# Fetching some gathered rows with single-row transfers from the scalar and sync queues in a relational graph kernel

## The edit

The last 16 tiles of the first relational layer and the last 32 of the second are no longer gathered by GpSimd. Each is instead fetched as 128 transfers of one row (256 bytes), with the row number read from the index tile into a register: 8 and 28 tiles by the scalar engine, in code that is written out for all 128 partitions, and 8 and 4 by the sync engine, which spreads its transfers between its confirmations of GpSimd's tiles. The last 32 tiles of each layer lie in slots of their own behind the ring, in the space of `x2w`, where the node rows are written later. The sync engine counts them after all of GpSimd's tiles, first its own and then the scalar engine's.

```diff
--- before.py
+++ after.py
@@ -51,10 +51,14 @@
 NK1 = 208
 NI1 = GB * NK1
 PIECES = NI1 // 4
+ACT_TILES = (8, 28)
+SP_TILES = (8, 4)
+POOL_TILES = [NT1 - ACT_TILES[l] - SP_TILES[l] for l in range(2)]
+ROW_SLOTS = NT1 - min(POOL_TILES)
 EPS = 1e-5
 assert 2 * TH * TC == (R + 1) * D and NB % 2 and NK % GU == 0 and NT % WIN == 0
 assert NI >= -(-E // P) + NW - 1 and NT >= NI - NW + 1
-assert NT1 % U == 0 and NT1 >= -(-E // P) and NI1 == NT1 + NB - 1 and NI1 == CB
+assert NT1 % U == 0 and all(n % U == 0 for n in POOL_TILES) and NT1 >= -(-E // P) and NI1 == NT1 + NB - 1 and NI1 == CB
 
 
 def passes(eng, n):
@@ -121,7 +125,8 @@
 
         cst = sb("cst", [P, C_T], F32)
         xh = sb("xh", [P, 2 * NB * D], F32)
-        x2w = sb("x2w", [P, NB * RW], F32)
+        both_rings = sb("rings", [P, RB * RW + NB * RW], F32)
+        ring, x2w = both_rings[:, 0:RB * RW], both_rings[:, RB * RW:(RB + NB) * RW]
         rowplan = sb("rowplan", [P, NI + 256], I32)
         wbuf = sb("wbuf", [P, (R + 1) * D], F32)
         xr = sb("xr", [P, P], F32)
@@ -130,7 +135,6 @@
         smalli = sb("smalli", [P, 4, NB + 1], I32)
         tick = sb("tick", [1, 4], F32)
         stat = sb("stat", [P, 4, 2 * NG], F32)
-        ring = sb("ring", [P, RB * RW], F32)
         ohr = sb("ohr", [P, U, P], F32)
         wm = sb("wm", [P, 4, D], F32)
         wa = sb("wa", [D, 2 * H], F32)
@@ -335,7 +339,33 @@
         slot = [sem(f"slot_dma{k}") for k in range(U)]
         weighed = [sem(f"groups_weighed{l}") for l in range(2)]
         groups_summed = [sem(f"groups_summed{l}") for l in range(2)]
-        GATHERED = [l * (NT1 // U) for l in range(3)]
+        GATHERED = [0, POOL_TILES[0] // U, sum(POOL_TILES) // U]
+        act_rows = [sem(f"act_rows{k}") for k in range(8)]
+        sp_rows = [sem(f"sp_rows{k}") for k in range(8)]
+        HAND_TILES = NT1 - ROW_SLOTS
+
+        def slot_of(t):
+            return t % RB * D if t < HAND_TILES else RB * RW + (t - HAND_TILES) * D
+
+        def fetch_row(eng, l, p, first, n, rows, k, landed):
+            at = slot_of(first + k)
+            eng.dma_start(both_rings[p:p + 1, at:at + D], table[bass.ds(rows[k], 1), :]).then_inc(landed[k % 8], 16)
+
+        def rows_of(eng, p, first, n):
+            return nc.values_load_multi_w_load_instructions(
+                idx1[p:p + 1, first:first + n], engines=[eng.engine], min_val=0, max_val=NB * P * R - 1,
+                skip_runtime_bounds_check_because="source below N times R plus kind below R + 1, as the sort has packed them")[1]
+
+        def fetch_rows(act, l):
+            first, n = NT1 - ACT_TILES[l], ACT_TILES[l]
+            for p in range(P):
+                rows = rows_of(act, p, first, n)
+                for k in range(n):
+                    fetch_row(act, l, p, first, n, rows, k, act_rows)
+
+        def rows_landed(sp, l, tiles, landed):
+            for k in range(8):
+                sp.wait_ge(landed[k], 16 * P * sum(len(range(k, tiles[j], 8)) for j in range(l + 1)))
 
 
         rows_in = sem("rows_in")
@@ -506,7 +536,7 @@
             return BEFORE + m + m // 2
 
         def gather_messages(pool, l):
-            for n in range(NT1 // GB):
+            for n in range(POOL_TILES[l] // GB):
 
                 wait(pool, tiles_in[l], (n + 1) * GB - U)
                 if n == RB // GB:
@@ -515,11 +545,11 @@
                     need = nc.values_load_multi_w_load_instructions(
                         at_need1[0:1, n - RB // GB:n - RB // GB + 1], engines=[pool.engine], min_val=1, max_val=NK1)[1]
                     pool.wait_ge(groups_summed[l], need[0])
-                wait(pool, pool_ticks, l * (NT1 // GB) + n)
+                wait(pool, pool_ticks, l * (POOL_TILES[0] // GB) + n)
                 nc.gpsimd.tensor_tensor(tick[:, 0:1], tick[:, 1:2], tick[:, 2:3], ALU.add).then_inc(pool_ticks, 1)
                 for t in range(n * GB, n * GB + GB):
                     nc.gpsimd.indirect_dma_start(
-                        ring[:, t % RB * D:t % RB * D + D], None, table, bass.IndirectOffsetOnAxis(ap=idx1[:, t:t + 1], axis=0),
+                        both_rings[:, slot_of(t):slot_of(t) + D], None, table, bass.IndirectOffsetOnAxis(ap=idx1[:, t:t + 1], axis=0),
                     ).then_inc(slot[t % U], 16)
 
         def confirm_tiles(sp, l, n):
@@ -528,6 +558,29 @@
                 for k in range(U):
 
                     sp.wait_ge(slot[k], i * 16 + 16 * (GATHERED[l] + 1)).then_inc(tiles_in[l], 1)
+
+        def confirm_and_fetch(sp, l):
+            first, n, begin = POOL_TILES[l], SP_TILES[l], 128
+            todo = [(p, k) for p in range(P) for k in range(n)]
+            done = 0
+            for t in range(POOL_TILES[l]):
+                sp.wait_ge(slot[t % U], 16 * (t // U + GATHERED[l] + 1)).then_inc(tiles_in[l], 1)
+                if t == begin:
+                    sp.wait_ge(piece_plan_ready, 1)
+                    wait_table(sp, l)
+                while done < len(todo) and t >= begin and done * (POOL_TILES[l] - 64 - begin) < len(todo) * (t - begin):
+                    p, k = todo[done]
+                    if k == 0:
+                        rows = rows_of(sp, p, first, n)
+                    fetch_row(sp, l, p, first, n, rows, k, sp_rows)
+                    done += 1
+            assert done == len(todo)
+            rows_landed(sp, l, SP_TILES, sp_rows)
+            for _ in range(n):
+                sp.wait_ge(slot[0], 16).then_inc(tiles_in[l], 1)
+            rows_landed(sp, l, ACT_TILES, act_rows)
+            for _ in range(ACT_TILES[l]):
+                sp.wait_ge(slot[0], 16).then_inc(tiles_in[l], 1)
 
         def weigh_group(dve, l, j, h):
             wait(dve, groups_summed[l], j - 1)
@@ -538,13 +591,13 @@
 
         def sum_group(pe, l, j, h):
             bins = batch_values(pe, at_bin1, j, (NB - 1) * D)
-            slots = batch_values(pe, at_slot1, j, (RB - 1) * D)
+            slots = batch_values(pe, at_slot1, j, slot_of(NT1 - 1))
             landed = nc.values_load_multi_w_load_instructions(
                 at_landed1[0:1, bass.ds(j, 1)], engines=[pe.engine], min_val=1, max_val=NT1)[1]
             wait(pe, weighed[l], j + 1)
             pe.wait_ge(tiles_in[l], landed[0])
             for k in range(GB):
-                ins = pe.matmul(ps[:, bass.ds(bins[k], D)], ohr[:, h * GB + k, :], ring[:, bass.ds(slots[k], D)],
+                ins = pe.matmul(ps[:, bass.ds(bins[k], D)], ohr[:, h * GB + k, :], both_rings[:, bass.ds(slots[k], D)],
                                 start=False, stop=False, skip_group_check=True)
             ins.then_inc(groups_summed[l], 1)
 
@@ -626,11 +679,11 @@
             for q in range(2):
                 sp.dma_start(w4[q][:, 0:R, :], W2.rearrange("r d h -> d r h")).then_inc(weights2_loaded, 16)
                 sp.dma_start(w4[q][:, R, :], Wl2).then_inc(weights2_loaded, 16)
-            confirm_tiles(sp, 0, NT1)
+            confirm_and_fetch(sp, 0)
             sp.wait_ge(groups_summed[0], NK1)
             sp.dma_start(step_no, consts[:, C_T:C_T + NI]).then_inc(steps_loaded, 16)
             store_table(sp, 1)
-            confirm_tiles(sp, 1, NT1)
+            confirm_and_fetch(sp, 1)
 
             sp.wait_ge(alpha_copied, 2)
             sp.dma_start(node_rows.rearrange("(p b) f -> p b f", b=NB), x2).then_inc(node_rows_stored, 16)
@@ -975,7 +1028,15 @@
                 link(V.scalar_tensor_tensor(tiles, tile_no[:, cols], 1.0, counted(c), ALU.add, ALU.subtract))
                 V.tensor_scalar(piece_bin[c % 2], counted(c), float(P), None, ALU.mult)
                 V.tensor_scalar(at_bin1[:, cols], counted(c)[0:1, :], float(D), -float(D), ALU.mult, ALU.add)
-                V.tensor_scalar(at_slot1[:, cols], tiles[64:65, :], RB - 1, 6, ALU.bitwise_and, ALU.logical_shift_left)
+                link(V.tensor_scalar(at_slot1[:, cols], tiles[64:65, :], RB - 1, 6, ALU.bitwise_and, ALU.logical_shift_left))
+                if c == 3:
+                    late = small.rearrange("p k b -> p (k b)")[64:65, 0:PIECES]
+                    for n in sorted({HAND_TILES, up(HAND_TILES, RB)}):
+                        if n < NT1:
+                            dve.wait_ge(v, links[0])
+                            link(V.tensor_scalar(late, tiles[64:65, :], n - 0.5,
+                                                 float(RB * D if n > HAND_TILES else slot_of(n) - n % RB * D), ALU.is_ge, ALU.mult))
+                            link(V.tensor_tensor(at_slot1[:, cols], at_slot1[:, cols], late, ALU.add))
                 V.tensor_scalar(at_landed1[:, c * PIECES // GB:(c + 1) * PIECES // GB], tiles[64:65, GB - 1:PIECES:GB], 1.0, None, ALU.add)
                 for h in holding1(c):
                     wait(dve, piece_choice_used, made - 3)
@@ -1282,6 +1343,9 @@
                 take_blocks(act, m, 1)
             act.wait_ge(first_nodes_ready, 2)
             act.dma_start(first_nodes.rearrange("a (q h) -> q (a h)", q=P), first_ends).then_inc(first_nodes_stored, 16)
```

(7 more changed lines are left out.)

## The computation

```python
def _rgcn_layer(x, src, dst, edge_type, W, Wl):
    n = x.shape[0]
    r = W.shape[0]
    xw = jnp.einsum('nd,rdh->rnh', x, W)
    msg = xw[edge_type, src]
    key = dst.astype(jnp.int32) * r + edge_type
    cnt = jax.ops.segment_sum(jnp.ones(key.shape, x.dtype), key, num_segments=n * r)
    norm = 1.0 / jnp.maximum(cnt[key], 1.0)
    agg = jax.ops.segment_sum(msg * norm[:, None], dst, num_segments=n)
    out = agg + x @ Wl
    return jax.nn.relu(out)
...
    h = _rgcn_layer(x, src, dst, edge_type, W1, Wl1)
    h = _rgcn_layer(h, src, dst, edge_type, W2, Wl2)
...
    x = _layernorm(x + _L0_gnn_ref(x, src, dst, edge_type_65, L0_gnn_W1, L0_gnn_Wl1, L0_gnn_W2, L0_gnn_Wl2), axis=-1)
    x = _layernorm(x + _L1_gnn_ref(x, edge_index_t, L1_gnn_W, L1_gnn_a, L1_gnn_merge_kernel), axis=-1)
```

## The kernel as it stood

| | |
|---|---|
| time, median of 3 | 7295.26 us (7289.98 to 7295.66) |
| profiled execution | 7303.75 us |
| its span | 7301.9 us, 90292 instructions |
| GpSimd (POOL) busy | 4878.0 us, 67% |
| TensorE (PE) busy | 3635.5 us, 50% |
| VectorE (DVE) busy | 3276.1 us, 45% |
| ScalarE (ACT) busy | 896.8 us, 12% |
| chain that ended last | POOL 41%, issue 20%, DMA 17%, DVE 10%, PE 7% |

### Its profile

One profiled execution on the slowest core, in us unless ns is written; L12 is line 12 of the kernel. 1 busy time (PEld: TensorE's weight loads), 2 busy tenths in 40 slices (PEclk: granted clock), 3 DMA queues, 4 the chain that ended last, 5 costly groups with the idle time before them and its releaser, 6 DMA issues.

```text
span 7301.9 us, 90292 instructions
## 1 busy us (share of the span) xinstructions
PE 3635.5 (50%) x18699; PEld 3125.8 (43%) x18700; DVE 3276.1 (45%) x10468; ACT 896.8 (12%) x2064; POOL 4878.0 (67%) x5477
## 2 busy tenths in 40 slices
PE   7763444434333359433333333334656555556555
PEld 4433333333333345333333333334555555555555
DVE  7995444555322224322222222223666666666665
ACT  5540000000000026100000000000111111111113
POOL 0018777777777740577777777776777777777770
PEclk8775555555555569655555555555555555555556
DMA  7451111111111139311111111113111111111121
GB/s 251 193 194 31 24 25 25 25 24 25 25 26 26 26 126 376 118 26 26 26 26 26 26 26 26 26 26 41 31 31 30 30 31 31 31 31 30 29 29 12
DMA packets 227457, 399.58 MB, mean 55 GB/s; under 512 B 120991, under 2 KB 122733, under 8 KB 201892
## 3 DMA queue, kind: packets, MB, share of 16 engines
q0 software_dynamic: 155648, 167.22, 13.0%
q1 hardware_dynamic: 70056, 224.30, 8.3%
q10 hardware_dynamic: 1404, 4.57, 0.2%
HBM read 183.24 MB, written 212.52 MB: 54 GB/s over the span
## 4 chain that ended last, share of the span: by engine, by line
POOL 41%; issue 20%; DMA 17%; DVE 10%; PE 7%; DVEq 3%; POOLq 2%; SPq 1%; ACT 0%; ACTq 0%
POOL ring L521 31%; DMA ring<-message_table,arena 12%; POOL ring L1530 10%; PE ps L429 4%; DMA ring<-node_rows,wbuf 4%; DVE arena L1197 2%; DVE arena L714 2%; DVE arena L715 2%; POOLq L515 1%; DVEq L573 1%; DVE ohr L1169 1%; DVE wbuf L1184 1%; DVEq L1174 1%; PE ps L1503 1%; DVEq L1197 1%
## 5 line engine op out<-in xcount | busy, mean ns | idle before, releaser
L521 POOL DMA_INDIRECT ring<-message_table,arena x3232 | 3177.2, 983 | 923.1 <-issue 765.4
L547 PE MATMUL ps<-ring,ohr 128*128 x6656 | 1526.9, 424 | 2550.1 <-SPq L530 2542.9
L547 PEld LDWEIGHTS ps<-ring,ohr 128*128 128x128 f32 x6656 | 1451.0, 331 | 2633.8 <-issue 2633.7
L535 DVE TENSOR_SCALAR ohr<-cst,arena 128x128 f32<-128x128 f32 x3328 | 901.6, 367 | 2836.8 <-PE ps L547 2836.5
L1530 POOL DMA_INDIRECT ring<-node_rows,wbuf x1632 | 1544.7, 946 | 465.8 <-issue 385.8
L1475 PE MATMUL ps<-ring,ohr 128*128 x4032 | 925.3, 421 | 80.2 <-DVE ohr L1169 80.2
L1475 PEld LDWEIGHTS ps<-ring,ohr 128*128 128x128 f32 x4032 | 879.1, 331 | 149.3 <-issue 149.3
L1197 DVE TENSOR_TENSOR arena<-arena,ps 128x65 f32 x2016 | 449.8, 223 | 507.3 <-issue 236.2
L1466 PE MATMUL ps<-identb,wbuf 128*16 128x128 bf16 x2016 | 257.1, 309 | 772.0 <-DVE wbuf L1161 772.0
L519 POOL TENSOR_TENSOR tick<-tick 1x1 f32<-1x1 f32 x404 | 96.6, 239 | 809.8 <-DMA message_table<-arena 802.8
L429 PE MATMUL ps<-wbuf,xrT 64*128 64x352 f32 x2352 | 557.9, 547 | 9.4 <-ACT arena L389 8.7
(11 more groups left out here) (232 smaller groups left out, 1772.4 us busy)
## 6 DMA issues: line engine op xcount, KB each, us to landing
message_table<-arena SPq DMA_DIRECT2D x58, 1056.0 KB, 4.6
message_table<-arena SPq DMA_DIRECT2D x58, 1024.0 KB, 4.6
ring<-message_table,arena POOLq DMA_INDIRECT x3232, 2.4
message_table<-x2w SPq DMA_DIRECT2D x40, 1056.0 KB, 4.7
ring<-node_rows,wbuf POOLq DMA_INDIRECT x1632, 2.5
message_table<-ohr SPq DMA_DIRECT2D x24, 1024.0 KB, 5.3
message_table<-x2w SPq DMA_DIRECT2D x16, 1024.0 KB, 3.9
wbuf<-in_L_gnn_W SPq DMA_DIRECT2D x4, 1040.0 KB, 10.3
```

Source lines behind the costliest of these rows:

```text
L521: nc.gpsimd.indirect_dma_start(ring[:, t % RB * D:t % RB * D + D], None, table, bass.IndirectOffsetOnAxis(ap=idx1[:, t:t + 1], axis=0),).t ...
L535: ins = nc.vector.tensor_scalar(ohr[:, h * GB + k, :], iota, rel[:, bass.ds(j * GB + k, 1)], weight[:, bass.ds(j * GB + k, 1)], ALU.is_equ ...
L547: ins = pe.matmul(ps[:, bass.ds(bins[k], D)], ohr[:, h * GB + k, :], ring[:, bass.ds(slots[k], D)], start=False, stop=False, skip_group_ch ...
```

## Forecast, written ahead of the run

GpSimd's stream of indirect transfers was taken to bound the two relational layers' gathers. 61 us off the path less 25 us of tails and sync's closing waits gave 36 us saved: 7,260 us, range 7,230 to 7,320 us.

## Measured

The kernel now needs 0.57% less time.

The changed kernel takes 7255.45 us (median of five, 7246.96 to 7258.9) against 7295.26 us before: 39.8 us less, ratio 0.9943, 95% interval 0.9932 to 0.9953. Its profiled execution took 7258.9 us, with a span of 7257.1 us; the lines that follow cut up this span.

A forecast was written before the change was run, and what follows sets the result against it.

The forecast's parts named there:

- GpSimd sets the pace, and 48 tiles fewer are worth 61 us: Gathers of both relational layers: GpSimd's indirect transfers bound them; 48 tiles fewer at 1.26 us take 61 us off the path.
- The row transfers run beside it for nothing: Both gathers: 1,024 + 3,584 row transfers on scalar, 1,024 + 512 on sync; GpSimd waits only for tiles eight back.
- Scalar just keeps up, at 0.34 us for the transfer plus 0.15 to 0.2 us for the row number and the address: Scalar's row transfers: those costs fit the 0.79 us a row available in the first gather and 0.56 us in the second.
- The feared way to slower: Second gather: at 0.675 us a row, scalar's 3,584 rows take 2,419 us against 2,040; kernel near 7,670 us; slower overall 0.22.
- Two and four groups of sums follow where one did, which at some 5 us a group adds 5 and 15 us: Gather ends: hand-fetched tiles are confirmed after GpSimd's, so more groups, some 4 to 5 us each, add 5 and 15 us.
- Sync's closing waits and counts add 5 us: Tail of the gathers: sync's closing waits and increments were to add about 5 us.

## Afterwards

### Why the prediction was right

The prediction was 7,260 us, a gain of 36 us, and the changed kernel took 7255.45 us against 7295.26 us. The main cause of the 39.8 us: GpSimd's stream of indirect transfers, 1.25 us a tile, bounds both gathers, and it has 48 tiles fewer. Between the profiles the two gathers shrank by 18.3 us (16 tiles) and 40.0 us (32 tiles), 58.3 us together, and the stretches behind GpSimd's last tile grew by 5.1 and 14.5 us. With no tile moved but the new arrangement of memory in place, the kernel took as long as before (7298.53 against 7298.44 us on one chip).

- *GpSimd sets the pace, and 48 tiles fewer are worth 61 us.* Right; 58.3 us were measured. It issued 891 instructions in the same 1000 us in both profiles, and a tile's instruction took 944 ns (median) in both. What is missing lies in the first gather, where 16 tiles brought 18.3 us and not 20, and that gather differs by some 5 us between profiles with the same number of tiles.
- *The row transfers run beside it for nothing.* Right. With all 6,144 of them left out the kernel took 7259.46 us, 39.0 us less than before, where the changed one gains 39.8 us; GpSimd's mean per tile was 985 ns without them and 986 ns with them. The Trainium skill, DMA: Bandwidth & Descriptors, section "SWDGE vs HWDGE vs iDMA", has it that transfers issued by scalar and sync get descriptors made in hardware while GpSimd's are made in software, and that both feed the same 16 DMA engines. The trace agrees as far as it goes: the row transfers' packets lie in two queues that it lists as hardware_dynamic and GpSimd's in one listed as software_dynamic, GpSimd's instructions did not lengthen, and the DMA engines were 15% busy. Its tiles landed 2.5 us after issue (median) with the transfers and without them.
- *Scalar just keeps up, at 0.34 us for the transfer plus 0.15 to 0.2 us for the row number and the address.* The rate was right, 0.479 us in the second gather and 0.535 us in the first, but partly by luck: the transfer was put too dear and the rest, for which no row of the kernel before stood, too cheap. In the trace the transfer takes 235 ns, two register instructions 37 and 29 ns, and a row's share of the load of row numbers is 2,044 / 28 = 73 ns in the second gather and 838 / 8 = 105 ns in the first. These make 374 and 406 ns; the rest, 105 and 129 ns a row, stands between the recorded instructions. "Just" was too narrow: scalar had 0.56 us a row to spend and ended 281 us ahead of GpSimd's last tile. The feared way to slower, a scalar engine that ends after GpSimd, exists all the same: with 40 tiles on scalar a row took 0.488 us and the kernel 7763.99 us, as TensorE sat idle for 516.8 us until the rows were in. At 0.479 us a row the 2,000 us of the second gather hold about 32 tiles, an estimate, which is four more than the change has on scalar.
- *Two and four groups of sums follow where one did, which at some 5 us a group adds 5 and 15 us.* The sizes were right, 5.1 and 14.5 us, and the path too, but the sizes by luck, since two errors cancel. Three and five groups follow, so that two and four came on top, and not one and three; in the first gather a group takes 3.6 us (three took 10.91 us), in the second 4.0 to 4.4 us from start to start, which makes 7.2 and 16.6 us. Of this 2.1 us come back in each gather, because GpSimd's last tile landed 2.5 us after its start, against 4.6 us before: the layer's last tiles, which land late when GpSimd fetches them, were fetched by hand. With the same number of tiles fetched by hand from number 1,536 on, so that GpSimd's own tiles come behind them, both tails fell back to 14.6 and 12.5 us (14.3 and 12.2 before the change) and the kernel took 7236.45 us.
- *Sync's closing waits and counts add 5 us.* Wrong: nothing shows. The groups of sums begin 2.8 us after the start of GpSimd's last tile, and with the row transfers and the waits for them left out it is 2.8 us too (4946.66 - 4943.88). The counting of the 32 tiles ends at 4951.4 us, under the first group, which runs until 4952.7 us. Without this term the forecast gain would have been 41 us and with it it was 36 us, where the stretches give 38.7 us.

One number must not be read as part of the gain: the profile of the changed kernel reaches its first gather 7.7 us earlier. Other executions with the same arrangement of memory reached it at 500.1 to 505.4 us, and the median with that arrangement and no tile moved shows no gain, within 0.1%. What makes this start differ was not looked into.

### What to carry to other kernels

Where one engine's issue rate bounds a gather, idle queues can take part of it row by row, even at 0.5 us a row against 1.25 us for 128. What counts is the idle engine's free time, here an estimated 32 tiles in 2,000 us, and well past that edge the loss is steep: 465.6 us with 40 tiles. Work out the rate with the register loads in it, not with the bare transfer. And put what is fetched aside ahead of the end of the order of consumption: 48 tiles gained 39.8 us as the last ones and 62.0 us when 48 or 64 of GpSimd's tiles still came behind them.

### What the runs showed of the hardware that was not expected

- Loading row numbers into registers is dear and grows with their count: on scalar one load took 838 ns (median) for 8 numbers, 1,562 ns for 20 and 2,044 ns for 28, and on sync 470 ns for 4 and 706 ns for 8. The Trainium skill, DMA: Bandwidth & Descriptors, section "Latency and other measured facts", gives such a load a floor of about 600 ns; sync's loads of four numbers were below it here, and the measurement decides. Many numbers to a load still pay: per row it is 105 ns with 8 and 73 ns with 28 on scalar.
- A single-row transfer of 256 bytes adds two packets to its queue. The queues' packets (queue, kind: packets, MB, share of 16 engines) were 70,056 and 1,404 before; after:

```profile
q1 hardware_dynamic: 73128, 224.70, 8.4%
q10 hardware_dynamic: 10620, 5.77, 0.3%
```

  That is 3,072 and 9,216 more, twice sync's 1,536 and twice scalar's 4,608 transfers. With the transfers left out the two queues were back at 70,056 and 1,404.
- The last tiles of a layer land late when GpSimd fetches them. In the second gather of the kernel before, where a tile landed 2.4 us after its start (median), sync's counts of the last five tiles came 3.3, 3.4, 3.8, 4.2 and 4.6 us after their starts. With the new arrangement of memory and no tile fetched by hand the last one took 4.7 us, and with the hand-fetched tiles from number 1,536 on 4.9 us; where the last tiles were the hand-fetched ones, GpSimd's last took 2.5 us. The 206,250 edges fill 1,611.3 tiles, so these five hold the padding, which is filled with one node and one kind and so reads one table row again and again. That this is the reason was not tested.
